# Hybrid linear-attention and expert layers on 8 cores: dummy activations ahead of each stage's ScalarE work, and the opening's token difference and first mix by halves of the columns

## The chip, the cores and the metric

One Trainium2 chip, 8 cores, each running the same program on its own two rows (sequences) of the batch of 16. The metric is the device time of the slowest core in microseconds (us), the median of the runs. Engines are TensorE (PE), VectorE (DVE), ScalarE (ACT), GpSimd (POOL) and SyncE (SP), each with its own queue worked in order; they meet only at semaphores.

## The reference, cut to what matters

```
x = x + attn_a(layernorm(x))      # RWKV-like: token shift, data-dependent mixes, decays, 16 heads
x = x + ffn(layernorm(x))         # 16 routed experts (4 picked) and 2 shared ones
x = x + attn_b(layernorm(x))      # delta rule, 8 heads
x = x + ffn(layernorm(x))
# inside attn_a, on the normalised x of shape (tokens 512, channels 256):
xx  = shift(x by one token) - x
xxx = x + xx * time_maa_x
m   = tanh(xxx @ maa_w1)          # 4 groups of 32, each then goes through maa_w2
xw, xk, xv, xr = x + xx * (time_maa_f + m_f @ maa_w2_f)
```

Matrix products run in float32 in attention and in two float16 parts in the experts.

## The kernel before, in words

Each core holds its two rows (row 0 and row 1, of 512 tokens by 256 channels) in SBUF. Channels lie on the 128 partitions after transposing, so the 256 columns are NH = 2 halves of 128. The program has two stages, each a block of five engine programs with its own semaphores, which end in a barrier of all engines. Stage 1 does attn_a of both rows and the first ffn of row 0; stage 2 does the first ffn of row 1, attn_b of both rows, and both last ffns. The order of steps on each engine comes from two lists written out by hand (SCHEDULE_1, SCHEDULE_2): `follow` walks the list and every engine issues its part of each step.

The opening of stage 1 is the chain norm_x.0, mix_in.0, mix_first.0, mix.0.0, use.0.0 and so on. SP issues the loads in this order: row 0 of x, the constants, seven small loads for the mixes (`ld_mix`), the projection weights, `LNA` and the bfloat16 constants (`ld_proj`, three loads), then the large gate and up weights. VectorE normalises x (L255 to L272); TensorE transposes it (L746) into two banks; ScalarE copies both banks to XT (L933, `mix_in`); VectorE takes the token difference XX (L1137) over both halves in one instruction and the first mix XF (L1141) in two, and signals `mixin` once; TensorE multiplies by W1 (L754, `mix_first`), two float32 products that accumulate in one bank, each shown as two records; ScalarE takes the tanh to TM (L939); TensorE's mixes (L761) and VectorE's L1152 and L1157 follow. Row 1 goes through the same functions later, at `mix_in.1` and `mix_first.1`, between the steps of row 0's attention; there ScalarE comes to its two copies after it has scaled and cast gate weights (L913, L916), and GpSimd works at products (L1329) and low parts of weights (L1259).

ScalarE's program of stage 1 starts with a wait for `ld_proj`, which is for work further on (`LNA` and the like), and its first instruction is the L933 copy, which also waits for TensorE's transposes. The activation tables aren't loaded by a line of the kernel: the compiler puts a table load ahead of an activation whose function isn't in the table that is in. It put one ahead of the first L933 copy, and one ahead of the first Silu of stage 2 (L448, the gate of the first expert).

Stage 2 opens with ffn_turn.0 of row 1: TensorE transposes N (L326), ScalarE scales and casts both banks (L425, L426), TensorE computes the router's products (L340), and goes on with the transposes of row 0 (L1490), the first gate product (L347) and the projections (L1498).

Of the kernel before, what the change touches and what calls it, by code (L numbers as in the profile page):

```python
# [6 lines left out]
CORES, ROWS, T, C = 8, 2, 512, 256  # L7
P = 128
# [116 lines left out]
def follow(order, *stages):  # L125

    for step in order:
        for named in stages:
            if step[0] in named:
                named[step[0]](*step[1:])  # L130
# [36 lines left out]
def hybrid_layers(nc, x, maa, maa_w1, maa_w2, decay_w1, decay_w2, time_decay, u_col, w_rkvo, ln_a,  # L167
# [5 lines left out]
    ALU, ACT, AX = mybir.AluOpType, mybir.ActivationFunctionType, mybir.AxisListType  # L173
# [4 lines left out]
    with ctx:  # L178
        def sb(name, shape, dt=f32, stack=ctx):
            return stack.enter_context(nc.sbuf_tensor(name, shape, dt))  # L180
# [403 lines left out]
        with ExitStack() as stack:  # L584
            sem = Sems(stack)

            def t(name, shape, dt=f32):
                return sb(name, shape, dt, stack)


            MAA = t("MAA", [P, 5, NH])
# [12 lines left out]
            SQ = wd.bitcast(f32).rearrange("p (a n) -> p a n", a=NH)  # L604
            SQ16 = wd.bitcast(bf16).rearrange("p (m a n) -> p m a n", m=2, a=NH)
            ONE = t("one", [P, 1], bf16)
            N2, RN_, NM = (t(n, [P, 2 * NE]) for n in ("norm2", "rnorm", "norm"))
            MX, MB = t("mx", [2 * NE, 1]), t("mb", [2 * NE, P])
            MS, RS, NN, RR = (t(n, [P, 2 * NE]) for n in ("ms", "rs", "nn", "rr"))
# [5 lines left out]
            XT, XX = t("xt", [P, NH, T + 1]), t("xx", [P, NH, T])  # L615
            TM, DT = t("tm", [P, T]), t("dt", [P, T])
            XF = t("xf", [P, 2, NH, T])
# [16 lines left out]

            DW2, TD = YN[0:64, :], YT[0:1, :]

            d_chain, p_zero, d_weights = sem("dve_chain"), sem("pool_cleared"), sem("decay_weights")
            ld_consts, ld_mix, ld_proj, ld_route = (sem("loaded_" + n) for n in ("consts", "mix", "projections", "router"))
            x_in = [sem(f"x{row}_loaded") for row in range(ROWS)]
            w_in = [sem(n) for n in ("gate_loaded", "up_loaded", "down_loaded")]  # L640
# [1 line left out]
            R = [sem.group(f"r{row}", "xt xx mixin m half mixed dt we wx dec ws k v r kt prod rx0 rx1 wm e p used kw s yv yr yn yt")  # L642
                 for row in range(ROWS)]
# [24 lines left out]
            def early(row):  # L668
                return second if row == 1 else first
# [13 lines left out]
            with nc.Block() as block:  # L683
# [26 lines left out]
                def _(pe):  # L710

                    def norms_sum(m):
                        pe.wait_ge(p_zero, 1)
                        pe.wait_ge(w["sq"], NH * (m + 1))
                        for e in range(NE):
                            for a in range(NH):
                                last = pe.matmul(YA[:, m * NE + e:m * NE + e + 1], SQ16[:, m, a, e * EH:e * EH + EH],
                                                 ONE[:, :], start=a == 0, stop=a == NH - 1)
                        last.then_inc(w["norm"], 1)
# [29 lines left out]
                    def mix_first(row):  # L749
                        b = early(row).take(pe, ("m", row))  # L750
                        pe.wait_ge(ld_mix, 7 * 16)
                        pe.wait_ge(R[row]["mixin"], 1)
                        for a in range(NH):
                            last = pe.matmul(b[:, :], W1[:, a, :], XF[:, 1, a, :], start=a == 0, stop=a == NH - 1)  # L754
                        last.then_inc(early(row).filled, 1)

# [144 lines left out]
                def _(act):  # L901
# [123 lines left out]
                    def turn_y(row, i):  # L1025
                        b = late.wait_fill(act, ("yT", row, i))
                        for a in range(NH):
# [6 lines left out]
                                  mix_in=mix_in, mix_first=mix_first, use=use, decay_rates=decay_rates, decays=decays,  # L1034
                                  prep=prep, args=args, spread_first=spread_first, spread_next=spread_next, turn_y=turn_y)
                    act.wait_ge(ld_proj, 3 * 16)
                    follow(ORDER_1, ffn.on_scalar(act), stages)

                @block.vector
                def _(dve):  # L1040
# [90 lines left out]
                    def mix_in(row):  # L1131
                        if row == 1:

                            dve.wait_ge(R[0]["mixed"], 4)
                            first.wait_fill(dve, (0, "r1"))
                        dve.wait_ge(R[row]["xt"], 2)
                        dve.tensor_tensor(XX[:, :, :], XT[:, :, 0:T], XT[:, :, 1:T + 1], ALU.subtract).then_inc(R[row]["xx"], 1)  # L1137
                        dve.wait_ge(R[row]["xx"], 1)
                        dve.wait_ge(ld_mix, 7 * 16)
                        for a in range(NH):  # L1140
                            last = dve.scalar_tensor_tensor(XF[:, 1, a, :], XX[:, a, :], MAA[:, 0, a:a + 1],  # L1141
                                                            XT[:, a, 1:T + 1], ALU.mult, ALU.add)
                        last.then_inc(R[row]["mixin"], 1)

                    def mix(row, f):
                        ring = early(row)
# [88 lines left out]
                    def norm_x1(row, i):  # L1235
# [5 lines left out]
                                  decay_weights=decay_weights, norm_x=norm_x, mix_in=mix_in, mix=mix,  # L1241
# [5 lines left out]
                def _(pool):  # L1247
# [100 lines left out]
                    def project_y(row, i):  # L1348
                        norms.root(pool, row, (i, i + 1), ("y", row, i))

                    pool.memset(ONE[:, :], 1.0)
                    pool.memset(KWP[:, :, :], 0.0)
                    pool.memset(DWM[:, :], 0.0).then_inc(p_zero, 1)
# [9 lines left out]
        with ExitStack() as stack:  # L1363
            sem = Sems(stack)
# [11 lines left out]
            XT = tile_of[0].rearrange("p (a n) -> p a n", a=NH)  # L1376
# [17 lines left out]
            UT, O = KHT, N  # L1394
            ostats, omv, ove = (t(n, [P, NT, k]) for n, k in (("ost", 6), ("omv", 2), ("ove", 2)))

            d_chain, vp_zero = sem("dve_chain"), sem("values_cleared")
            ld_delta, ld_eye, stored = sem("delta_loaded"), sem("eye_loaded"), sem("outputs_stored")
            D = [sem.group(f"d{row}", "zero kx xt vb kb vbb ov orr kc qk sq ss rn kh pt turn exp a st0 st1 mat inv tst mul "
                                      "tz tld wv wk ks vs up s o os") for row in range(ROWS)]  # L1400
# [34 lines left out]
            with nc.Block() as block:  # L1435
# [177 lines left out]
                def _(act):  # L1613
# [67 lines left out]
                    def update(row, g):  # L1681
                        if g % 4 == 3:
# [2 lines left out]

                    stages = dict(project_in=project_in, project=project, turn=turn, pairs=pairs, apply=apply,
                                  key_state=key_state, update=update)
                    follow(ORDER_2, ffn.on_scalar(act), stages)

                @block.vector  # L1690
# [130 lines left out]
                @block.gpsimd  # L1821
                def _(pool):
                    def norm_x2(row):
                        norms.root(pool, row, (0, NT), ("x", row))

                    def project_in(row):
                        if row == 1:

                            late.wait_fill(pool, ("wv", 0, 1))
                        pool.memset(KX, 0.0).then_inc(D[row]["zero"], 1)  # L1830

                    def project(row, i):
                        pool.wait_ge(D[row]["ss"], i + 1)
                        pool.tensor_tensor(SS[:, i, 1, :], SS[:, i, 0, :], K32["nhalf"][:, 0:DH], ALU.pow).then_inc(D[row]["rn"], 1)

                        beta = SG[:, i % 2, C:C + DH].unsqueeze(2).to_broadcast([P, DH, DN])
                        pool.wait_ge(D[row]["kh"], i + 1)
                        pool.tensor_tensor(KB[:, i, :].rearrange("p (h n) -> p h n", n=DN),
                                           KH[row][:, i, :].rearrange("p (h n) -> p h n", n=DN), beta, ALU.mult)\
                            .then_inc(D[row]["kb"], 1)  # L1840
                        pool.wait_ge(D[row]["vb"], i + 1)
                        vb = VB[:, i, :].rearrange("p (h n) -> p h n", n=DN)
                        pool.tensor_tensor(vb, vb, beta, ALU.mult).then_inc(D[row]["vbb"], 1)

                    def turn(row, i):
                        pool.wait_ge(D[row]["turn"], 3 * i + 1)
                        if i >= 1:
                            early(row).wait_fill(pool, ("ap", row, i - 1))
                        toks = slice(i * P, i * P + P)
                        for a in range(NH):  # L1850
                            last = pool.tensor_tensor(
                                QX[:, a, :, :], QT[row][:, a, toks].unsqueeze(1).to_broadcast([P, 4, P]),
                                K32["heads4"][:, :].unsqueeze(2).to_broadcast([P, 4, P]), ALU.mult)
                        last.then_inc(D[row]["exp"], 1)

                    def invert(row, r, step):

                        if step == 1 and r <= NT:
                            early(row).wait_fill(pool, ("ap", row, NT - 1))
                            pool.memset(tile_of[r - 1], 0.0).then_inc(D[row]["tz"], 1)  # L1860

                    def finish(row, i, part):
                        if part == 0:
                            pool.wait_ge(D[row]["ov"], i + 1)
                            pool.tensor_tensor(ove[:, i, 1:2], ove[:, i, 0:1], K32["nhalf"][:, 0:1], ALU.pow)\
                                .then_inc(D[row]["orr"], 1)
                        elif part == 3:
                            norms.root(pool, row, (i, i + 1), ("y", row, i))

                    pool.memset(VP[:, :, :], 0.0).then_inc(vp_zero, 1)  # L1870
                    stages = dict(norm_x2=norm_x2, project_in=project_in, project=project, turn=turn, invert=invert, finish=finish)
                    follow(ORDER_2, ffn.on_gpsimd(pool), stages)
# [80 lines left out]
```

## Time and profile before

| | us |
|---|---|
| median of 3 runs | 737.77 |
| the 3 runs | 724.66, 737.77, 750.81 |
| the profiled execution | 724.18 |
| its span on its slowest core (core 2) | 722.1 |
| spans of the 8 cores | 709.7 to 722.1 |
| stage 2 starts on core 2 at | 321.1 |

All rows are of the profiled execution, and of core 2 where no other core is named. The profiled execution lies 13.59 us under the median and 0.48 us under the lowest run; its span is 2.08 us under its own time. Engines busy on core 2: PE 83%, DVE 60%, ACT 34%, POOL 34%. A timeline row gives start, busy time, engine, line, operation, output and inputs; in brackets stands how long the engine had been idle before and what ended the wait.

### The profile page before, as it was taken

The page shows a single profiled execution, that of the slowest core. Times are in us where ns is not written, and L with a number is a line of the kernel's source. Part 1 is how long each engine was busy: PE and PEld are TensorE (multiplying, and loading weights), DVE is VectorE, ACT ScalarE, POOL GpSimd, SP SyncE. Part 2 cuts the span into 40 slices and gives each one's busy share as a digit, 9 for nine tenths or more (in the row PEclk, how much of TensorE's full clock was granted, in tenths as well). Part 3 has the DMA queues.
Part 4 walks back from the last instruction along what each step waited for, and adds up shares of the span by engine and source line. Part 5 has one row for each costly group of instructions (what it writes and reads, how often), then busy time and mean ns, then how long its engine had stood idle before and what let it go on. Part 6 is the DMA issues. An engine that isn't in the chain of part 4 may idle for free. (4 is left out here: it accounts for less than half of the span.)

```text
span 722.1 us, 11550 instructions; the slowest of 8 cores (709.7 to 722.1 us)
## 1 busy us (share of the span) xinstructions
PE 597.5 (83%) x4518; PEld 372.0 (52%) x4526; DVE 434.2 (60%) x882; ACT 247.1 (34%) x499; POOL 246.4 (34%) x219
## 2 busy tenths in 40 slices
PE   1688387798769999969789988975489999979996
PEld 0155244565445656645455546654356666645564
DVE  3244266767687785545739975369962545683333
ACT  1331928333533223325442323631122222323332
POOL 1006364922444423234843243731011222222322
PEclk9988689677898999988999999999589999999999
DMA  8600004000002002111051211010022101103220
GB/s 220 216 1 0 0 1 132 1 2 0 1 1 90 15 16 70 48 39 50 16 148 59 67 50 18 16 46 1 3 57 90 44 31 45 30 30 103 74 59 30
DMA packets 35784, 34.71 MB, mean 48 GB/s; under 512 B 19601, under 2 KB 25810, under 8 KB 35218
## 3 DMA queue, kind: packets, MB, share of 16 engines
q1 hardware_dynamic: 35730, 33.98, 16.4%
q8 instruction: 36, 0.59, 0.3%
q14 instruction: 18, 0.15, 0.1%
HBM read 30.69 MB, written 3.28 MB: 47 GB/s over the span
## 5 line engine op out<-in xcount | busy, mean ns | idle before, releaser
L467 POOL TENSOR_TENSOR fb_hp<-fb_h,fb_hp 128x512 f16<-128x512 f32 x54 | 65.0, 1204 | 160.2 <-ACT fb_hp L456 160.2
L384 PE MATMUL bank<-WD,fb_hp 128*128 128x256 f16 x648 | 80.8, 273 | 8.2 <-POOL fb_hp L467 7.8
L554 DVE TENSOR_TENSOR fb_th<-fb_th,fb_spread 128x512 f32<-128x512 f32 x48 | 36.4, 758 | 68.8 <-ACT fb_th L448 55.3
L384 PEld LDWEIGHTS bank<-WD,fb_hp 128*128 128x128 f16 x648 | 61.6, 98 | 29.9 <-POOL fb_hp L467 14.7
L456 ACT CAST fb_hp<-fb_h 128x512 f16<-128x512 f32 x54 | 33.4, 618 | 92.6 <-DVE fb_h L563 92.4
L347 PE MATMUL bank<-fb_xt,WG 128*128 128x512 f16 x216 | 55.4, 390 | 0.5 <-DVE fb_xt L484 0.5
L347 PE MATMUL bank<-fb_xt,WU 128*128 128x512 f16 x216 | 55.0, 387 | 0.3 <-DVE fb_h L563 0.3
L448 ACT ACTIVATE fb_th<-bank,FS 128x512 f32<-128x512 f32 x54 | 37.1, 687 | 51.2 <-PE bank L347 51.0
L265 POOL TENSOR_TENSOR ve<-ve,consts 128x1 f32<-128x1 f32 (+1 forms) x20 | 16.4, 819 | 111.7 <-DVE ve L260 111.7
L563 DVE SCALAR_TENSOR_TENSOR fb_h<-bank,FU,fb_th 128x512 f32<-128x512 f32 x54 | 40.5, 750 | 10.6 <-PE bank L347 7.2
L467 POOL TENSOR_TENSOR gate_down<-gate_down 128x512 f16<-128x512 f32 x18 | 20.8, 1153 | 51.0 <-ACT gate_down L456 50.9
L347 PEld LDWEIGHTS bank<-fb_xt,WU 128*128 128x128 f16 x216 | 20.7, 100 | 25.8 <-issue 3.4
L384 PE MATMUL bank<-WD,gate_down 128*128 128x256 f16 x216 | 29.3, 285 | 3.3 <-POOL gate_down L467 3.3
L347 PEld LDWEIGHTS bank<-fb_xt,WG 128*128 128x128 f16 x216 | 21.6, 100 | 19.1 <-issue 2.9
L1569 PE MATMUL bank<-d_s,kbT 128*32 128x128 f32 x128 | 20.2, 281 | 11.0 <-DVE d_s L1792 11.0
L1792 DVE TENSOR_TENSOR d_s<-bank,consts 128x256 f32<-128x256 f32 x30 | 12.7, 422 | 27.0 <-PE bank L1599 26.5
L347 PE MATMUL bank<-gate_down,WG 128*128 128x512 f16 x108 | 28.0, 396 | 0.0
L384 PEld LDWEIGHTS bank<-WD,gate_down 128*128 128x128 f16 x216 | 21.4, 101 | 11.0 <-POOL gate_down L467 6.2
L347 PE MATMUL bank<-qT,WU 128*128 128x512 f16 x108 | 26.4, 379 | 0.5 <-DVE fb_h L563 0.5
L1152 DVE SCALAR_TENSOR_TENSOR xf<-bank,MAA,xx 128x512 f32<-128x512 f32 x16 | 12.0, 750 | 24.3 <-PE bank L761 23.4
L347 PE MATMUL bank<-gate_down,WU 128*128 128x512 f16 x108 | 26.6, 380 | 0.0
L347 PE MATMUL bank<-qT,WG 128*128 128x512 f16 x108 | 26.3, 379 | 0.0
(317 smaller groups left out, 1272.8 us busy)
## 6 DMA issues: line engine op xcount, KB each, us to landing
fb_spread<-fb_weights SPq DMA_DIRECT2D x48, 256.0 KB, 3.2
up<-fa_weights SPq DMA_DIRECT2D x12, 256.0 KB, 3.2
gate_down<-in_gate SPq DMA_DIRECT2D x1, 2304.0 KB, 13.5
up<-in_up SPq DMA_DIRECT2D x1, 2304.0 KB, 19.8
gate_down<-in_down SPq DMA_DIRECT2D x1, 2304.0 KB, 10.6
X<-in_x SPq DMA_DIRECT2D x2, 512.0 KB, 13.6
WR<-in_w_rkvo SPq DMA_DIRECT2D x1, 1024.0 KB, 7.4
gate_down<-fa_weights SPq DMA_DIRECT2D x4, 256.0 KB, 3.1
```

What stands on the lines that cost most here:

```text
L265: pool.tensor_tensor(ve[row][:, a:b, 1], ve[row][:, a:b, 0], K32["nhalf"][:, 0:b - a], ALU.pow)\
L347: last = pe.matmul(bank[:, :], w[:, pw, a, e * EH:e * EH + EH], self.xt[k][:, px, a, :], start=a == 0 and n == 0, stop=a == NH - 1 and n == 2)
L384: last = pe.matmul((YA, YB)[t // 2][:, (t % 2) * C:(t % 2) * C + C], self.hp[:, e % 2, ph, t * P:t * P + P], WD[:, pw, e, :], start=e == 0 ...
L448: act.activation(self.th[:, :], GB[:, :], ACT.Silu, scale=FS[:, e:e + 1]).then_inc(self.s["tanh"], 1)
L456: act.copy(self.hp[:, e % 2, 0, :], self.h[:, :]).then_inc(self.s["hi"], 1)
L467: eng.tensor_tensor(self.hp[:, e % 2, 1, :], self.h[:, :], self.hp[:, e % 2, 0, :], ALU.subtract)\
L554: dve.tensor_tensor(th, th, self.spread[r % SLOTS], ALU.mult).then_inc(self.s["wd"], 1)
L563: dve.scalar_tensor_tensor(self.h[:, :], UBK[:, :], self.up_factor[:, e:e + 1], th, ALU.mult, ALU.mult).then_inc(self.s["h"], 1)
L1152: dve.scalar_tensor_tensor(XF[:, f % 2, a, :], b[:, :], MAA[:, f + 1, a:a + 1], XX[:, a, :], ALU.add, ALU.mult).then_inc(R[row]["half"], 1)
L1569: last = pe.matmul(KS[rows, a * P:a * P + P], KBT[row][:, a, toks], S[:, a, :], start=False, stop=a == NH - 1)
L1792: dve.tensor_tensor(S[:, :, :], SP[:, 0:C].rearrange("p (a n) -> p a n", a=NH), K32["same32"][:, :].unsqueeze(1).to_broadcast([P, NH, P]), ...
```

## The change

Four things. (1) Stage 1: GpSimd clears a small tile WARM first of all, and ScalarE, after its wait for `ld_proj` and a wait for that tile, takes a Tanh of one column of it, ahead of its first copy. (2) Stage 2: the same with WARM2 and a Silu, as ScalarE's first instruction of the stage. (3) In `mix_in` VectorE waits for each half of XT on its own, takes the difference of that half, then that half's first mix, and signals `mixin` per half. (4) TensorE's `mix_first` waits for `mixin` before each half's product. Both rows go through (3) and (4).

```
@@ TensorE, mix_first
-                        pe.wait_ge(R[row]["mixin"], 1)
-                        for a in range(NH):
+                        for a in range(NH):
+                            pe.wait_ge(R[row]["mixin"], a + 1)
                             last = pe.matmul(b[:, :], W1[:, a, :], XF[:, 1, a, :], start=a == 0, stop=a == NH - 1)
@@ ScalarE, stage 1
                     act.wait_ge(ld_proj, 3 * 16)
+                    act.wait_ge(warm, 1)
+                    act.activation(WARM[:, 1:2], WARM[:, 0:1], ACT.Tanh)
                     follow(ORDER_1, ffn.on_scalar(act), stages)
@@ VectorE, mix_in
-                        dve.wait_ge(R[row]["xt"], 2)
-                        dve.tensor_tensor(XX[:, :, :], XT[:, :, 0:T], XT[:, :, 1:T + 1], ALU.subtract).then_inc(R[row]["xx"], 1)
-                        dve.wait_ge(R[row]["xx"], 1)
                         dve.wait_ge(ld_mix, 7 * 16)
                         for a in range(NH):
-                            last = dve.scalar_tensor_tensor(XF[:, 1, a, :], XX[:, a, :], MAA[:, 0, a:a + 1],
-                                                            XT[:, a, 1:T + 1], ALU.mult, ALU.add)
-                        last.then_inc(R[row]["mixin"], 1)
+                            dve.wait_ge(R[row]["xt"], a + 1)
+                            dve.tensor_tensor(XX[:, a, :], XT[:, a, 0:T], XT[:, a, 1:T + 1], ALU.subtract)\
+                               .then_inc(R[row]["xx"], 1)
+                            dve.wait_ge(R[row]["xx"], a + 1)
+                            dve.scalar_tensor_tensor(XF[:, 1, a, :], XX[:, a, :], MAA[:, 0, a:a + 1],
+                                                     XT[:, a, 1:T + 1], ALU.mult, ALU.add).then_inc(R[row]["mixin"], 1)
@@ GpSimd, stage 1
+                    pool.memset(WARM[:, :], 0.0).then_inc(warm, 1)
                     pool.memset(ONE[:, :], 1.0)
@@ ScalarE, stage 2
+                    act.wait_ge(warm2, 1)
+                    act.activation(WARM2[:, 1:2], WARM2[:, 0:1], ACT.Silu)
                     follow(ORDER_2, ffn.on_scalar(act), stages)
@@ GpSimd, stage 2
+                    pool.memset(WARM2[:, :], 0.0).then_inc(warm2, 1)
                     pool.memset(VP[:, :, :], 0.0).then_inc(vp_zero, 1)
```

Beside these there are only the tiles WARM and WARM2 (128 by 2, float32) and the semaphores `warm` and `warm2`.

## Rows read from the trace of the kernel before

**Rows 1.** The cores view: span and mean granted TensorE clock.

```profile
core 1: 710.6 us, clock 0.925
core 2: 722.1 us, clock 0.924
```

**Rows 2.** Timeline of ScalarE on core 2, opening, tanh and small activations.

```profile
13.67 1.28 ACT L933 ACT_TABLE_LOAD   x1 [13.67 <-PE bank L746]
17.21 1.28 ACT L933 COPY xt<-bank 128x512 f32<-128x512 f32 x2 [2.26 <-DMA consts<-in_c]
25.14 0.60 ACT L939 ACTIVATE tm<-bank 128x512 f32<-128x512 f32 x1 [6.64 <-PE bank L754]
...
72.72 0.18 ACT L979 ACTIVATE ws<-bank 128x16 f32<-128x16 f32 x1
73.01 2.10 ACT L913 ACTIVATE gate_down<-gate_down,rs 128x256 f32<-128x256 f32 x5
```

**Rows 3.** ScalarE's first copy on core 0, the shortest wait behind its load.

```profile
14.96 1.29 ACT L933 COPY xt<-bank 128x512 f32<-128x512 f32 x2 [0.39 <-DMA consts<-in_c]
```

**Rows 4.** Timeline of core 2, opening: VectorE's difference and mix, TensorE's products; last a half-sized VectorE product.

```profile
18.53 1.23 DVE L1137 TENSOR_TENSOR xx<-xt 128x1024 f32<-128x1024 f32 x1 [3.72 <-ACT xt L933]
19.79 1.42 DVE L1141 SCALAR_TENSOR_TENSOR xf<-xx,MAA,xt 128x512 f32<-128x512 f32 x2
21.36 3.75 PE L754 MATMUL bank<-xf,W 128*128 128x512 f32 x4 [6.92 <-DVE xf L1141]
...
25.79 3.77 PE L761 MATMUL bank<-tm,W 32*128 32x512 f32 x4 [0.69 <-ACT tm L939]
...
59.33 0.20 DVE L1046 TENSOR_SCALAR norm<-bank 128x36 f32<-128x36 f32 x1 [0.75 <-PE bank L717]
...
309.44 0.69 DVE L554 TENSOR_TENSOR gate_down<-gate_down,up 128x512 f32<-128x512 f32 x1
```

**Rows 5.** Timeline of core 1: its tanh, first mix product and L1046.

```profile
23.98 0.60 ACT L939 ACTIVATE tm<-bank 128x512 f32<-128x512 f32 x1 [6.64 <-PE bank L754]
...
24.63 1.98 PE L761 MATMUL bank<-tm,W 32*128 32x512 f32 x4 [0.69 <-ACT tm L939]
...
54.17 0.18 DVE L1046 TENSOR_SCALAR norm<-bank 128x36 f32<-128x36 f32 x1
```

**Rows 6.** Timeline of core 2, row 1's difference and first mix.

```profile
82.34 1.28 ACT L933 COPY xt<-bank 128x512 f32<-128x512 f32 x2
...
83.76 1.23 DVE L1137 TENSOR_TENSOR xx<-xt 128x1024 f32<-128x1024 f32 x1 [11.16 <-ACT xt L933]
...
85.02 3.51 DVE L1141 SCALAR_TENSOR_TENSOR xf<-xx,MAA,xt 128x512 f32<-128x512 f32 x2
85.17 2.81 POOL L1329 TENSOR_TENSOR rk<-rT,kT 128x1024 f32<-128x1024 f32 x1 [10.96 <-ACT kT L990]
...
88.68 3.75 PE L754 MATMUL bank<-xf,W 128*128 128x512 f32 x4 [1.94 <-DVE xf L1141]
...
95.62 1.90 POOL L1288 TENSOR_TENSOR rx<-rT,consts 128x1024 f32<-128x1024 f32 x1 [0.55 <-PE bank L836]
...
98.41 2.52 DVE L1157 TENSOR_TENSOR xf<-xf,xt 128x1024 f32<-128x1024 f32 x1
```

**Rows 7.** Timeline of core 2, opening of stage 2, up to its first Silu.

```profile
321.10 0.95 POOL L1870 MEMSET vp<- 128x1024 f32 x1 [4.40 <-POOLq L241]
...
322.24 0.60 ACT L425 ACTIVATE fb_x<-bank 128x512 f32<-128x512 f32 x1 [6.76 <-PE bank L326]
...
323.86 3.59 PE L340 MATMUL bank<-WRT,fb_x 128*128 128x16 f32 x16 [1.67 <-ACT fb_x L425]
...
329.04 2.13 PE L347 MATMUL bank<-fb_xt,WG 128*128 128x512 f16 x6
...
329.97 1.28 ACT L448 ACT_TABLE_LOAD   x1
...
331.26 0.69 ACT L448 ACTIVATE fb_th<-bank,FS 128x512 f32<-128x512 f32 x1
```

More of the change, by code:

```diff
@@ L606, in hybrid_layers @@
             ONE = t("one", [P, 1], bf16)
+            WARM = t("warm", [P, 2])
             N2, RN_, NM = (t(n, [P, 2 * NE]) for n in ("norm2", "rnorm", "norm"))
@@ L635, in hybrid_layers @@
             DW2, TD = YN[0:64, :], YT[0:1, :]
-            d_chain, p_zero, d_weights = sem("dve_chain"), sem("pool_cleared"), sem("decay_weights")
+            d_chain, p_zero, d_weights, warm = sem("dve_chain"), sem("pool_cleared"), sem("decay_weights"), sem("warm_tile")
             ld_consts, ld_mix, ld_proj, ld_route = (sem("loaded_" + n) for n in ("consts", "mix", "projections", "router"))
@@ L1395, in hybrid_layers @@
             ostats, omv, ove = (t(n, [P, NT, k]) for n, k in (("ost", 6), ("omv", 2), ("ove", 2)))
-            d_chain, vp_zero = sem("dve_chain"), sem("values_cleared")
+            d_chain, vp_zero, warm2 = sem("dve_chain"), sem("values_cleared"), sem("warm_tile2")
+            WARM2 = t("warm2", [P, 2])
             ld_delta, ld_eye, stored = sem("delta_loaded"), sem("eye_loaded"), sem("outputs_stored")
```

## The prediction

> **What bounds the kernel now.** I read the cores first. Core 2 is the slowest and sets the metric [rows 1], so every sum is made on it. Then I read the timeline where the diff touches: the opening, row 1's first mix and the opening of stage 2. The reader should ask of each row what ended the idle time before it.
>
> In the opening nothing but a chain of dependent steps runs. VectorE had been idle 3.72 us before the token difference, TensorE 6.92 us before the first mix, ScalarE 6.64 us before the tanh [rows 2, 4]. A microsecond saved there is a microsecond for all that follows, as no load is waited for behind it: the only transfer in the chain's waits is the one that ends ScalarE's wait for its first copy.
>
> That wait decides what the early table load is worth. The load runs at 13.67, as soon as TensorE has filled the first bank, and is over at 14.95; the copy starts at 17.21, after 2.26 us more, on the landing of the constants, the last of the projection loads [rows 2]. Of the two waits ahead of the copy, the load got the one for the bank and the copy kept the one for the transfers. On core 0, with the shortest such wait, there were still 0.39 us [rows 3]. So the load is hidden already.
>
> **The opening's table load: 0 gained, 0.2 paid.** The load's cover is the transfer; without it 1.28 us would be to gain, and that isn't the case here. The dummy Tanh stands behind the same wait for `ld_proj` and is one instruction more between it and the copy. Of ScalarE's small activations one of 128x16 takes 0.18 and the next starts 0.29 after it [rows 2]. A 128x1 one isn't in the trace; between 0 and 0.29 I take 0.2, near the top, as both have nearly the same fixed part. I assume that the waits are dealt out as before, so that the load follows the wait for `warm` (at about 1 us, hidden) and the dummy keeps `ld_proj`. If the load stood behind `ld_proj` instead, it would be 1.28 dearer (a rival below). GpSimd's tiny memset is ahead of work that VectorE doesn't ask for until 12 us: 0.
>
> **The opening's halves: 1.9 gained.** Before: two copies of 0.64 (17.21 to 18.49), difference 1.23, two mixes 1.42, TensorE starts at 21.36, its 3.75 end at 25.11 [rows 2, 4]. After: the first copy ends at 17.85, VectorE starts at 17.89. A half difference is a 128x512 product of two float32 operands, 0.69 by the gate's row [rows 4] (half of 1.23 would be 0.62); a half mix is 0.71. With 0.03 between them that is 1.43, to 19.32. TensorE followed VectorE's end by 0.15 (21.21 to 21.36), so it starts at 19.47: 1.89 earlier. Does it then wait for the second half? VectorE has that ready at 19.35 + 1.43 = 20.78; TensorE's first half takes half of 3.75, to 21.3. No wait; the product still ends 3.75 after it began. The two added waits on VectorE and one on TensorE have nothing queued behind them that could run. Less the dummy: 1.7.
>
> **Row 1's halves: 0.9 gained.** Here ScalarE copies at 82.34 to 83.62, VectorE's difference waits for both halves (11.16 idle) and its second mix is caught by GpSimd's L1329: two mixes 3.51 instead of 1.42. TensorE idles 1.94 for it [rows 6]. By halves, VectorE starts at 83.0, has the first half mixed at 84.5, and TensorE can start when it is free, at 88.68 - 1.94 = 86.74. The second mix starts at about 85.2, still runs into L1329 (to 87.98), and as before is done at 88.0 to 88.5, which is when TensorE's first half ends (86.74 + 1.87 = 88.6). So the product ends up to 1.94 earlier. Not all of it stays: GpSimd had only 0.55 idle before L1288, and the add at L1157, 2.52 beside GpSimd's work against 1.23 alone, ends about where GpSimd lets it [rows 4, 6]. Ends: 0 and 1.94. I take 0.9, nearer to the 0.55 of GpSimd.
>
> **Stage 2: 0 gained, 0.35 paid.** The load at 329.97 looks exposed, as nothing was waited for between its end and the Silu. But the gate product that the Silu reads ends at 329.04 + 2.13 = 331.17, and the load at 331.25 [rows 7]: removing it gives 0.1 at most. Put first, it starts with the stage at 321.10, ends at 322.38, the dummy adds 0.2, and the copy L425 can go at 322.58 instead of 322.24: 0.34 later. TensorE's router product waits for just that copy (1.67 idle), and is followed without a pause by the transposes and the gate. Ends: +0.34 - 0.1 = 0.24, and 0 if the engine leaves the barrier earlier or its transposes end later; above, the next rival. I take 0.35. What is late next: the router's product, hence the first gate.
>
> A rule speaks against this change. The Trainium skill, "ScalarE: Activation LUTs", section "What ACT_TABLE_LOAD costs", puts a drain of 1380 ns beside the load's 1283, some 2.66 us for every switch. By it stage 2 would pay 1.7 instead of 0.35 and the sum would be -0.9. The trace agrees with the 1.28 but shows no drain: the Silu starts 0.01 after the load ended, and core 0's copy at 0.39 [rows 3, 7].
>
> **Sum:** -1.7 - 0.9 + 0.35 = -2.25, say -2.2 us of the profiled execution's 724.18 (span 722.1 and 2.08 around it): 722.0. The median of the runs shown is 13.6 above that execution; the same -2.2 from 737.77 gives 735.6, my predicted time.
>
> **The rivals.**
> - Row 1's gain is absorbed wholly (GpSimd bounds the steps there): -1.35, so 736.4. For it: 0.55 of slack on GpSimd; against: TensorE's clear 1.94 of idle. 0.20.
> - The load is longer than its record, by a hold behind it. Rows allow 0.39 at most; then stage 2 pays 0.74, sum -1.9, 735.9. 0.07. By the drain of the Trainium skill's page the time of this rival would be 736.9.
> - The clock changes its moment. TensorE ran the first mix product in 3.77 on core 2 and in 1.98 on core 1, as at half and at full clock, after the same work; from tanh to L1046 core 2 took 34.2 us and core 1 30.2 [rows 2, 4, 5]. An earlier start can turn core 2 to the better pattern, up to 4.0: -6.2, 731.6; elsewhere in the program it can turn to a worse one by as much. 0.13.
> - Slower: the dummies block ScalarE's in-order queue. If the load runs only after `ld_proj` in stage 1, the copy is 1.28 + 0.2 late; if ScalarE is let out of the barrier as late as the bank is filled (322.2), stage 2 pays the same 1.48. Against 1.89 from the opening and nothing from row 1: +1.1, 738.9. It decides if the opening's load starts after 17.2. Against it: how the waits were dealt out [rows 2]. 0.08.
> - The change does nothing measurable is among the above, as every sum is below 1%.
>
> **Numbers.** My forecast has 0.52. The shifts span +1.1 to -6.2; the runs of the kernel before span 724.66 to 750.81, wider than any case, and a median of few can fall anywhere among them. I take 721 (somewhat below 724.66 - 2.2) to 748, leaving 2 in 10 to the ends beyond and to medians near 750. 2% is 14.8 us, about what can be told from no change; no case reaches it. Within 2%: 0.91; faster 0.06, slower 0.03, for a clock pattern that holds through the whole program.
>
> **What would show it.** Right: a table load near 1 us and one at stage 2's first instant; the first copy about 0.2 behind the landing; TensorE's L754 about 1.6 after the first copy's end; the interval from the first copy's start to the tanh 6.0 instead of 7.93; L754 of row 1 with no idle for VectorE; L425 at 1.5 after the stage's start instead of 1.14. Wrong: a load between the landing and the copy, a wait between L754's halves, a gain of 1.28 in either stage, or row 1's scores starting no earlier.

## The result

The changed kernel takes 719.43 us, the median of 11 runs (717.77 to 777.89), against 724.97 for the kernel before, also of 11 (720.21 to 753.46). The ratio is 0.9933, interval 0.9908 to 0.9959; measured once more beside the experiments it was 0.9898 (0.9862 to 0.9934). So the kernel is 0.7 to 1.0% faster. I had forecast 2.2 us less and a time of 735.6, range 721 to 748: the direction was right, the gain was more than twice my sum, and the time lies below the range. In some executions cores of one die run at a lower clock and the program takes longer; the ratios and means in this document leave them out, but two of the three runs of the kernel before that I had been shown (737.77 and 750.81) were of that kind, and I had taken their median as the level.

The profiled execution, at 717.9 us, by core:

```profile
core 0: 713.0 us, clock 0.918
...
core 2: 713.9 us, clock 0.919
core 3: 710.6 us, clock 0.928
core 4: 716.1 us, clock 0.919
...
core 7: 712.6 us, clock 0.906
```

Core 2, which had set the time at 722.1 [rows 1], is 8.2 us faster, and another core is now the slowest. Such changes of place matter below: the metric is the slowest of eight cores, and they lie 5.5 to 17.8 us apart. I therefore read every comparison twice: at the slowest core, which is the time, and at the mean span of the eight cores over all executions, which is steadier (standard error 0.2 to 0.5 us for one kernel).

### The opening, before and after

Core 2 after the change, ScalarE's timeline:

```profile
0.92 1.28 ACT L1039 ACT_TABLE_LOAD   x1 [0.92 <-POOL warm L1354]
16.48 0.20 ACT L1039 ACTIVATE warm<-warm 128x1 f32<-128x1 f32 x1 [14.28 <-DMA consts<-in_c]
16.59 1.27 ACT L934 COPY xt<-bank 128x512 f32<-128x512 f32 x2
22.44 0.60 ACT L940 ACTIVATE tm<-bank 128x512 f32<-128x512 f32 x1 [4.58 <-PE bank L755]
```

This answers to [rows 2]. The load is at 0.92, released by GpSimd's tiny memset, and the dummy Tanh waits 14.28 us for the constants: the waits were dealt out as assumed. The same transfer then lets the copy go. The load had never been what the copy waited for, so taking it away gives nothing. The dummy costs 0.11, not 0.2: it takes 0.20, but the copy starts 0.11 after it started. The Trainium skill, "ScalarE: Activation LUTs", section "What ACT_TABLE_LOAD costs", says just that, 186 ns for a short activation with immediate scale and bias and an overlap of some 93 ns; the trace agrees with both. The two starts in [rows 2], from which I took 0.29 as the most, show no such overlap.

VectorE and TensorE in the same stretch, against [rows 4]:

```profile
17.26 0.69 DVE L1142 TENSOR_TENSOR xx<-xt 128x512 f32<-128x512 f32 x1 [4.00 <-ACT xt L934]
17.99 0.75 DVE L1145 SCALAR_TENSOR_TENSOR xf<-xx,MAA,xt 128x512 f32<-128x512 f32 x1
18.66 0.68 DVE L1142 TENSOR_TENSOR xx<-xt 128x512 f32<-128x512 f32 x1
...
18.88 3.52 PE L755 MATMUL bank<-xf,W 128*128 128x512 f32 x4 [6.84 <-DVE xf L1145]
19.37 0.75 DVE L1145 SCALAR_TENSOR_TENSOR xf<-xx,MAA,xt 128x512 f32<-128x512 f32 x1
```

The first copy's start to TensorE's first product is 2.29 us; it was 4.15. Over the eight cores the means are 2.30 and 4.14: 1.84 gained, against 1.89 in the prediction. From the copy to the tanh it is 5.85 here (7.93 before), as TensorE's clock rose in the last part of the product; 6.03 on the mean of the cores.

### Row 1, before and after

```profile
78.52 0.69 DVE L1142 TENSOR_TENSOR xx<-xt 128x512 f32<-128x512 f32 x1 [10.46 <-ACT xt L934]
79.24 0.75 DVE L1145 SCALAR_TENSOR_TENSOR xf<-xx,MAA,xt 128x512 f32<-128x512 f32 x1
...
79.91 0.69 DVE L1142 TENSOR_TENSOR xx<-xt 128x512 f32<-128x512 f32 x1
...
80.58 1.91 PE L826 MATMUL bank<-wm,consts 128*128 128x512 f32 x2
80.64 0.75 DVE L1145 SCALAR_TENSOR_TENSOR xf<-xx,MAA,xt 128x512 f32<-128x512 f32 x1
80.93 2.67 POOL L1332 TENSOR_TENSOR rk<-rT,kT 128x1024 f32<-128x1024 f32 x1 [11.26 <-ACT kT L991]
...
82.29 2.48 PE L755 MATMUL bank<-xf,W 128*128 128x512 f32 x4
...
84.70 1.08 PE L837 MATMUL bank<-rx,kT 128*64 128x512 f32 x4
```

This is core 2's timeline after the change, against [rows 6]. Two things differ from what I had worked out. The second mix starts 0.29 before GpSimd's product and is through in 0.75, so it isn't caught at all; before, the two mixes took 3.51. And TensorE no longer pauses: its product is recorded at 2.48 where it had been 3.75, since the clock came up inside it. Before, TensorE had stood idle 1.94 us ahead of it. The granted clock of core 2 was at the lower level (0.50) up to 12.5 us behind row 1's copy before, and up to 5.7 us behind it now. In all profiles, e1's too, that moment lies 9.1 to 12.5 us behind the copy on the 40 cores with row 1 undivided and 5.1 to 5.8 us behind it on the 56 with halves. Whether the missing pause or the earlier start brings it on isn't shown. From row 1's first copy to the first scores it was 9.91 us on the mean core; now it is 6.80. Of these 3.1 us the next steps take back one: on core 2 the issue of the down weights' load, an event that needs GpSimd's low parts, stood 26.85 us behind the copy (82.34 to 109.19) and stands 24.78 behind it (77.81 to 102.59), 2.07 earlier.

Of the two differences only the second matters. In e6, which has the halves in row 1 and no dummies, GpSimd starts at the same moment as the second mix and the mix is caught (core 2; it copies at 79.94):

```profile
82.76 2.35 POOL L1340 TENSOR_TENSOR rk<-rT,kT 128x1024 f32<-128x1024 f32 x1 [10.96 <-ACT kT L991]
82.77 2.90 DVE L1144 SCALAR_TENSOR_TENSOR xf<-xx,MAA,xt 128x512 f32<-128x512 f32 x1
...
84.13 2.72 PE L755 MATMUL bank<-xf,W 128*128 128x512 f32 x4
```

The product then starts 4.19 behind the copy (4.48 in the change, 6.33 before) and the scores 6.84, as early as in the change (core 2: 6.89). All cores of e2, e4 and e6 are like this; why GpSimd comes 0.3 later in the change, e7, e8 and e10 stays open. So of the 3.1 us some 1.9 to 2.1 are TensorE's earlier start, and 0.9 to 1.3 its clock.

### Stage 2, before and after

Core 4 opens stage 2 after the change so:

```profile
310.63 1.28 ACT L1694 ACT_TABLE_LOAD   x1 [4.92 <-PEq L241]
...
311.92 0.20 ACT L1694 ACTIVATE warm<-warm 128x1 f32<-128x1 f32 x1
...
312.65 0.60 ACT L425 ACTIVATE fb_x<-bank 128x512 f32<-128x512 f32 x1 [0.52 <-PE bank L326]
...
321.93 0.69 ACT L448 ACTIVATE fb_th<-bank,FS 128x512 f32<-128x512 f32 x1 [1.65 <-PE bank L347]
```

The load starts with the stage. On this core TensorE transposes at the low clock (1.94 us for L326), ScalarE waits another 0.52 for it, and the load costs nothing. Where the transposes are quick (1.06), the copy L425 moved from 1.14 behind the stage's start to 1.40, the router's product from 2.77 to 3.01: 0.24 lost. The first Silu waits 1.65 for the gate's product with no load ahead of it; before, the load was over 0.01 before it [rows 7]. Nothing was gained there.

The rule of the Trainium skill that I had weighed (same page and section, a drain of 1380 ns beside the load) isn't borne out: the dummy starts 0.01 after the load's end, and with quick transposes the copy is late by 0.26 in all.

### The profile page after: what moved, and what is told of

Same layout as the page of the kernel before. It is cut to its first block and busy times, and to the rows that moved or that the text cites. A ratio compares the mean times of both kernels' runs of the same rounds, so it can differ in the third digit from the quotient of the medians.

```text
span 716.1 us, 11556 instructions; the slowest of 8 cores (709.9 to 716.1 us)
## 1 busy us (share of the span) xinstructions
PE 598.1 (84%) x4518; PEld 373.8 (52%) x4526; DVE 431.8 (60%) x884; ACT 247.5 (35%) x501; POOL 247.4 (35%) x221
## 5 line engine op out<-in xcount | busy, mean ns | idle before, releaser
L384 PEld LDWEIGHTS bank<-WD,fb_hp 128*128 128x128 f16 x648 | 62.1, 99 | 29.7 <-POOL fb_hp L467 13.6
```

What stands on the lines that cost most here:

```text
L384: last = pe.matmul((YA, YB)[t // 2][:, (t % 2) * C:(t % 2) * C + C], self.hp[:, e % 2, ph, t * P:t * P + P], WD[:, pw, e, :], start=e == 0 ...
```

## The experiments

Means are of the eight cores over all executions of that kernel; the kernel before had 714.4, 714.6 and 714.7 in the three sets (26, 14 and 13 executions), the changed one 711.3 and 710.2. Theory A: the halves are the whole gain, as steps taken off the path. Theory B: the early loads are part of it. Theory C: it is a draw of clock patterns.

**e1, the kernel before against itself.** No edit.

> The kernel before against itself, to see how far equal programs lie apart and how its eight cores spread. Theory A (the gain is steps of work): ratio 1.000 within 0.003; the mean span of its cores lies some 3 us above the changed kernel's 711.3 (seven executions), the slowest core at 717 to 722. Theory C (the slowest of eight cores is a draw of clock patterns, and the change moved only the draw): the mean span lies within 1 us of 711.3, and only the slowest core differs.

Ratio 1.0002 (0.9973 to 1.0031), mean 714.3. That is 2.9 us above the changed kernel's mean, with an error of 0.6, so the gain comes back when measured again and isn't the luck of one measurement. C falls as the sole cause; that the halves themselves move the clock's patterns is another matter, taken up below.

**e2, halves without dummies.**

```
# of the change, only mix_in's and mix_first's loops by halves
-  act.wait_ge(warm, 1);  act.activation(WARM[:, 1:2], WARM[:, 0:1], ACT.Tanh)
-  act.wait_ge(warm2, 1); act.activation(WARM2[:, 1:2], WARM2[:, 0:1], ACT.Silu)
```

> Difference and first mix by halves in both rows, no dummy activation in either stage. Theory A (halves are all of the gain, dummies a small loss): ratio 0.992 to 0.994, as much as the whole change or 0.3 to 0.6 us more; from the first copy to the tanh 6.1 us (7.93 before), no Tanh of 0.20 ahead of the copy; stage 2 opens as before, with the copy of the transposed x some 1.1 us after the stage's start. Theory B (the early loads give part of it): ratio 0.996, half of the gain missing. Theory C: any ratio of 0.992 to 1.0, with a mean span over the cores 3 us under before.

Ratio 0.9957 (0.9932 to 0.9982), mean 711.3: 3.1 us under before, the same mean as the change's first measurement. The ratio is B's number, the mean is A's. I go by the mean, as e3 tells the two apart.

**e3, dummies without halves.**

```
-  halves in mix_in and mix_first (as in the kernel before)
   act.activation(WARM...Tanh), act.activation(WARM2...Silu) kept
```

> Both dummy activations, difference and mix undivided as before. Theory A: ratio 1.000 to 1.001 (+0.2 us in the opening and 0 to 0.35 us in stage 2), copy to tanh 7.9 us, the first copy 0.1 to 0.2 behind the landing of the constants. Theory B: ratio 0.996 to 0.998, 1.3 us for each load taken off. Theory C: 0.997 to 1.003, by the draw of the clock alone.

Ratio 1.0001 (0.9978 to 1.0024), mean 714.4, the mean of before to 0.1. The loads stand at 0.92 and at the stage's start on all cores, as in the change, and no time moved. B falls; the 0.1 to 0.35 of loss that A expects is below what this can tell.

**e5 and e6, halves in one row.**

```
+  if row == 0:   # e5; row == 1 in e6
       ... difference and mix by halves, mixin per half
+  else:
       ... undivided, as before
-  pe.wait_ge(R[row]["mixin"], a + 1)
+  pe.wait_ge(R[row]["mixin"], a + 1 if row == 0 else 1)   # e5
```

> Halves in row 0 alone (the opening), row 1's difference and mix undivided, no dummy activation. Theory A: the opening's 1.85 us from copy to TensorE's first product reach the end on every core: mean span of the cores 714.4 - 1.9 = 712.5, ratio about 0.997; row 1 from its copy to its scores 9.6 to 10.0 us as before. Rival D (the opening's share is lost or doubled by TensorE's clock, which comes up at another moment after an earlier start): mean span 714.4 or 710.5, and a tanh-to-L1046 interval that is 2 us off the 30.2 to 34.3 seen so far on its mean.

> Halves in row 1 alone. Theory A: the 3.1 us on the mean core less the opening's 1.85 are row 1's: mean span 713.2, ratio 0.998; from row 1's copy to its scores 6.9 instead of 9.6 to 10.0 us, from its copy to the issue of the down weights' load 24.8 instead of 26.85. Rival E (the steps behind row 1's mix end where GpSimd lets them, as the prediction's rival had it): mean span 714.4, ratio 1.000.

Neither has a dummy. e5: ratio 0.9954 (0.9910 to 0.9998), mean 713.0, 1.6 under the 714.6 of its set, with an error of 0.5. From the copy to TensorE's product 2.32, from row 1's copy to its scores 9.97 as before. The 1.84 us of the opening arrive nearly whole. e6: ratio 0.9970 (0.9938 to 1.0002), mean 713.2, 1.5 under; row 1's interval 6.83, the opening's 4.14. The two add up to 3.1, what e2 has together. Rival E, which in my prediction had 0.20, is out by its mean (1.5, error 0.5) and at the scores; the ratio's interval just reaches 1.

**e7, the change once more.**

> The changed kernel once more beside the others, for its mean over the cores. Theory A: mean span 711.3 to 711.6, equal to halves without dummies within 0.5 us. Theory B (the early loads help the slowest core): 0.5 to 1.5 us under halves alone.

Ratio 0.9898 (0.9862 to 0.9934), mean 710.2; the first measurement had 711.3. The two differ by 1.2, with an error of 0.6, which is more than I can explain. Together they lie 0.6 under e2, with an error of 0.6: whether the dummies give the slowest core a few tenths stays open, and e3 says that by themselves they don't.

**e9, the wait moved, nothing else.** If a transfer covers the load, the wait for that transfer is the thing to attack. ScalarE needs the projection loads for the first time in `turn_y.0.0`.

```
 # turn_y
     b = late.wait_fill(act, ("yT", row, i))
+    if (row, i) == (0, 0):
+        act.wait_ge(ld_proj, 3 * 16)
 # start of ScalarE's program
-act.wait_ge(ld_proj, 3 * 16)
```

> The kernel before with ScalarE's wait for the projection loads moved to the first yT and nothing else: no halves, no dummy. Theory A, from the runs so far (with the wait moved the table load runs at 0.73 us by itself, as the copy's only wait rides on the copy): first copy at 10.8 to 13.7 us instead of 14 to 18.7; mean span of the cores 714.5 - 3.9 = 710.6, ratio 0.994 to 0.996; so the whole change's gain of 3.1 to 4.5 us is to be had by moving one wait. Rival (VectorE's decay weights, 2.4 us behind x's normalising, take the place of the wait): the difference starts as late as VectorE is free, and only 2.5 us arrive.

Ratio 0.9927 (0.9894 to 0.9961), mean 710.1, 4.6 under the 714.7 of its set, with an error of 0.6: one moved wait is worth as much as the whole change (3.1 and 4.5 in its two measurements) or more. The first copies start at 12.05 on the mean core instead of 16.30. The rival is partly right as well: from copy to product it is now 4.64 instead of 4.14, since on the cores whose x came early VectorE is still at the decay weights.

**e8, that with halves; e4, that with the whole change.**

> ScalarE's wait for the projection loads moved to the first yT, halves in both rows, no early load of either table: the load now stands between the transposes and the first copy with no transfer to cover it. Theory A: the first copy starts 1.4 us after the first half's transposes instead of 0.1; VectorE is busy with the decay weights for the first 1.2 us of that anyway, so the tanh is 0.6 to 0.8 us later than with the early load and the mean span 708.4 to 708.7 (707.8 with it). Theory B': with the cover gone the whole 1.28 shows, mean span 709.1.

> The changed kernel with ScalarE's wait for the projection loads moved from its first instruction to the first yT (turn_y.0.0), where their data is first read by it. Theory A (the transfer covers the load, and the load is worth something only without that cover): the first copy starts 0.1 us after the transposes of the first half, some 9.5 to 13.5 us from the start instead of 14.6 to 17.3, and VectorE, which works at the decay weights for 2.4 us more, takes the difference at 12 to 15; everything up to the tanh is 2.5 to 4 us earlier; ratio to before 0.988 to 0.990. Theory C: the same shift up to the tanh, but the end moves by anything from 0 to 6 us.

e4: ratio 0.9914 (0.9885 to 0.9943), mean 707.8. e8: 0.9883 (0.9835 to 0.9931), mean 706.9. Both of my expectations of e8 were wrong. I expected the load between transposes and copy; ScalarE's timeline of e8 on core 0 shows it elsewhere:

```profile
0.73 1.28 ACT L934 ACT_TABLE_LOAD   x1 [0.73 <-PEq L1943]
11.26 0.59 ACT L934 COPY xt<-bank 128x512 f32<-128x512 f32 x1 [9.24 <-PE bank L747]
12.11 0.59 ACT L934 COPY xt<-bank 128x512 f32<-128x512 f32 x1 [0.27 <-PE bank L747]
```

With two waits ahead of the copy, the load had been held behind one of them. With one, that wait rides on the copy itself, and the load in front of it runs at once. The load is at 0.73 on all cores of e8, e9 and e10. So the dummies aren't needed even where the cover is gone: moving the wait frees the load too. e4, which has them, is at 707.8, not under e8.

**e10, with VectorE's decay weights behind mix_in.0.** Row 0's difference by halves is then the next thing VectorE does.

```
-    norm_x.0 decay_weights mix_in.0 mix_first.0 ...
+    norm_x.0 mix_in.0 decay_weights mix_first.0 ...
 # decay_weights
-    dve.memset(XT[:, :, 0:1], 0.0)
 # mix_in
+    if row == 0:
+        link(dve.memset(XT[:, :, 0:1], 0.0))
```

> Halves in both rows, the wait for the projection loads moved to the first yT, no dummy, and VectorE's decay weights put behind mix_in.0 instead of ahead of it (the clearing of XT's first column goes ahead of the difference). Theory A: VectorE takes the first half's difference 0.1 us behind the first copy, up to 2 us earlier on cores whose x came late; the mean span falls from the 706.9 of the same kernel without this move to 705.5 to 706. Theory C (a step of 1 us is lost in the clock's moments): 706.9 within 0.6.

Ratio 0.9855 (0.9830 to 0.9880), mean 706.5, median 712.65: the fastest kernel of the study, 1.5% under the kernel before, faster than the change in both measures (714.25 was the change's lowest run, 710.66 this one's). From copy to product it is 2.35 on the mean core, against 2.98 in e8. The step over e8 in the mean, 0.4, is within the error.

### Why the slowest core gained more than the mean

At the mean the change gives 3.1 (4.5 the second time); at the slowest core some 4.3 to 4.8 (718.0 against the 722.3 of the first set of experiments; 4.8 by its own ratio) and 7.0 (723.4 to 716.4, device times). The stretch from row 1's first copy to the start of stage 2 explains part of it. In the four profiles of kernels with row 1 undivided (before, e3, e5, e9; 32 cores) it took 230.6 to 231.3 us on 23 cores, 234.5 on 5 and 238.7 to 238.8 on 4, one in each profile; and in each that core was the slowest of the eight. In the seven profiles with row 1 by halves (56 cores) no core exceeds 235.2, and 12 have 227.2 to 227.7. The long pattern is one of the clock. Windows of the kernel before, core 2 (the long one) and then core 4, cut at the same times behind row 1's copy, 94 us and more; the third number from the end is the granted clock:

```profile
176.34:200.00 23.66, 18.76 (x70) 11.10 (x70) 15.52 (x28) 14.04 (x25) 9.01 (x4) 0.77 0.00 1
200.00:228.00 28.00, 22.24 (x163) 12.46 (x161) 22.67 (x34) 7.92 (x19) 13.20 (x12) 0.88 0.15 49
228.00:256.00 28.00, 27.32 (x249) 17.54 (x250) 21.75 (x46) 10.99 (x27) 11.97 (x13) 0.94 0.07 20
```

```profile
172.25:196.00 23.75, 20.44 (x81) 10.92 (x82) 15.85 (x31) 15.84 (x30) 9.92 (x7) 0.86 0.00 1
196.00:224.00 28.00, 22.79 (x203) 15.66 (x206) 25.54 (x39) 9.44 (x23) 14.48 (x11) 0.94 0.19 55
224.00:252.00 28.00, 27.79 (x270) 17.65 (x269) 23.14 (x49) 8.97 (x20) 11.62 (x14) 1.00 0.08 24
```

(The columns after the length of the stretch are busy time and instructions of TensorE's matmuls, its weight loads, VectorE, ScalarE and GpSimd; then clock, DMA share and GB/s.) The clock stands at 0.77, 0.88 and 0.94 instead of 0.86, 0.94 and 1.00; by the end of the stage that core is 8 us later. Over the whole stretch the clock's shortfall (the length times one less the granted clock) is 31.9 us on core 2 and 24.8 on core 4, 7.1 of the 8.0. Core 4 of e5 shows the same three numbers to 0.01 (0.78, 0.88, 0.94).

The same stretch also says what becomes of row 1's 3.1 us. In e2 and e6, and in the change and e7 (16 cores each), the steps still run 3.0 to 3.5 us ahead of the undivided ones 89 us behind the copy, at the mean core and at the median one. From 156 us on it is 2.1 at the mean, but only 0.4 to 0.8 at the median core. Over the whole stretch the median core takes 231.0 with halves (all 56) and 230.9 without; the means are 230.7 and 232.4. So at the end of the stage row 1's halves don't save three microseconds on each core: most cores are where they were, 12 of 56 are some 3.4 us shorter than the usual 230.7 (none of 32 before), and 5 of 56 take 234 or more (9 of 32 before).

That the halves shift row 1's steps out of this pattern is a reading of eleven profiles, not a test: no run sets the pattern on purpose, and why it comes on one core and not on another stays open.

## Why the prediction was wrong, point by point

- **The level.** The largest miss in the time: 735.6 is 16.2 above 719.43. I added 13.6 us for the median of the three runs shown over the profiled execution; over 11 runs the median is 0.8 above it (724.97 to 724.18). That is 12.8 of the 16.2, the gain the other 3.4. The sum against the profiled execution gave 722.0, and 719.43 is 2.6 under that.
- **The low end of the range.** Level and gain together put the time below it, and the gain alone would have been enough: my 2.2 off 724.97 is 722.8, inside 721 to 748, and 719.43 is not. I set the low end somewhat below the lowest run shown less my sum, as if no gain could be more than twice the sum; besides, a later run of the kernel before was lower, at 720.21.
- **The opening's load at 0.** Right (e3, and the constants' wait in the trace after), and the assumption on which wait holds the load too. The dummy's 0.2 was 0.11.
- **The opening's halves, 1.9.** Right: 1.84 on the path, 1.6 at the end (e5, error 0.5), no wait between TensorE's halves that lengthened it.
- **Row 1's halves, 0.9.** The term that was mis-sized. It was 3.1 at the scores, 2.07 some 25 us later and 1.5 at the end on the mean core (e6, error 0.5, so the end alone wouldn't rule out 0.9). Two steps failed. I gave the product's clock nothing: I had it at 3.75 on either side, and it was 2.48 (2.72 in e6) as the clock came up. And I took GpSimd's 0.55 of slack for the bound, though the path went on through TensorE and VectorE: GpSimd's next product (L1288, now L1291) starts only 0.74 earlier behind the copy on core 2, but VectorE's add beside it (L1157, now L1160) ends 3.07 earlier. That the second mix went ahead of GpSimd's product, where I had it caught, wasn't the reason: in e6 it was caught, and the scores came as early. What I didn't foresee at all is that the gain at the end of the stage comes by the clock's patterns, on some cores much and on most nothing.
- **Stage 2, +0.35.** Right in kind, 0.24 where the transposes are quick, 0 where they are slow. At the end e3 shows 0.0, with an error of 0.4.
- **The sum.** At the mean core it is 1.6 + 1.5 less some tenths, 3.1, where I had 2.25, and 4.5 in the second measurement. The metric moved by more; in the profiles the slowest core has lost its worst pattern. My clock rival had this (0.13, up to 4.0 for core 2), but placed it between the tanh and L1046, where nothing changed on the mean (31.8 before, 32.5 and 31.5 after); it lay in row 1's stretch.
- **Slower, and within 2%.** The slower rival (a load behind `ld_proj`) didn't come about; the load ran at 0.92. The change stayed within 2%, as given 0.91.

## What to carry to other kernels

An early dummy activation is worth only the time for which the table load would be the last thing that the first real one waits for: look at what released the instruction behind the table load, and if it was a transfer, ask whether that wait has to stand there at all. Here moving it gave as much as the change and freed the load besides. Where ScalarE, VectorE and TensorE take turns on a whole tile, signal by halves: here it took 1.84 of 4.14 us off the path, and where TensorE had paused for it, its clock also came up 5.1 to 5.8 us behind the copy instead of 9.1 to 12.5. A step that comes earlier can be lost again: 3.1 us at row 1's scores were 1.5 at the end of the program, so measure at the end. When the metric is the slowest of eight cores, read the mean of the cores beside it and take the level from more than three runs.

## What the runs showed of the hardware

The table load took 1.28 us wherever it stood, with the next activation 0.01 behind it in stage 2. It was held behind one of the two waits of its activation (10.6 to 13.7 us from the start before, 0.92 in the change); with a single wait it ran at 0.73. A VectorE mix of 128x512 took 0.75 alone and 2.84 beside GpSimd's product, the two in 3.51 instead of 1.42 [rows 6]; starting 0.29 us ahead of GpSimd spared it the whole delay, and starting at the same moment did not (2.90, e6). Equal programs on the eight cores, with equal data shapes, lie 5.5 to 17.8 us apart in one execution, and a stretch of 230.7 us can take 234.5 or 238.8, of which 3.7 and 7.1 us are the granted clock's.
